# Second and third attention of an eight-layer kernel in other forms: scores in four column groups, a running maximum, and rounding on one engine

## The edit

In the second attention the score matmuls write four groups of 32 PSUM partitions, one batch of every four in each, so that four sums over 4 batches stand side by side; ScalarE copies them to SBUF and a matmul with a 0/1 matrix (`pick`) adds the groups. The mix is made the other way round: the attention is the stationary operand, 32 columns wide, the context the moving one, 512 columns at once, again in four groups; two copies, eight transposes and two more copies bring it into the layout of the next product. Gamma, beta and the gates are multiplied ahead of time, so that behind the norm there are one multiplication and one addition a tile, and the two tiles go through the turn and the projection one after the other. In the third attention both halves of a unit are rounded on POOL; VectorE makes, for each half, scores times the negative step into a scratch tile with a running minimum, the second half starting from the first half's result. So the first half's exponential is taken against the first half's maximum, and the factor between the two maxima comes from an exponential of one column on ScalarE; it goes into POOL's rounding as its scale and into the sum at the end. VectorE copies the first half of the turned levels, ScalarE the second. Two additions elsewhere wait on another semaphore.

```diff
+            GROUPS = 4
+            WIDE = P // GROUPS
+            DEEP = BATCH // GROUPS
+            attT = take([H, WIDE])
+            pick = take([ROWS])
...
+            mixed = carve(C, wide_at, C_WORDS)([H, DEEP, P])
+            sums_by_group = gatedT.rearrange("p k t -> p (k t)")[:, 0:H * P]
+            shift = xnT[:].rearrange("p k t -> p (k t)").rearrange("p (t c) -> p t c", t=T)
+            Q, Q2, GB, ST, OB, GT, PR = 0, 1, 2, 3, 0, 3, 1
+            MIXED, TURNED_MIXED = (4, 0), (1, 2)
...
-                vs.mark(nc.vector.tensor_tensor(masked, ps[0:ROWS, ST, 0:H * P].rearrange("p (h t) -> p h t", h=H), decay, ALU.mult))
+                vs.mark(nc.vector.tensor_tensor(masked, ps[0:ROWS, ST, H * P:2 * H * P].rearrange("p (h t) -> p h t", h=H), decay, ALU.mult))
...
                 keys_steps(vs, UNITS - 1)
+                eng.wait_ge(cm, 2)
+                nc.vector.tensor_copy(mixed[:, 1, :, :].rearrange("p k c -> p (k c)"), ps[:, MIXED[1], :]).then_inc(cc_v, 1)
                 keys_vector(vs, UNITS - 1)
-                for n in range(KB * VCH):
-                    values_largest(vs, n)
+
+                eng.wait_ge(copied, GATES_COPIED)
+                vs.mark(nc.vector.tensor_tensor(shift, gates, beta.unsqueeze(1).broadcast_to([P, T, D]), ALU.mult))
...
-                vs.mark(nc.vector.tensor_tensor(nrm, nrm, gamma.unsqueeze(1).broadcast_to([P, T, D]), ALU.mult))
-                vs.wait()
-                vs.mark(nc.vector.tensor_tensor(nrm, nrm, beta.unsqueeze(1).broadcast_to([P, T, D]), ALU.add))
-                vs.wait()
-                eng.wait_ge(gc, 1)
-                nc.vector.tensor_tensor(gated, nrm, gates, ALU.mult).then_inc(gated_made, 1)
-                eng.wait_ge(pr, 1)
-                nc.vector.tensor_tensor(x_res[:], x_res[:], both(PR), ALU.add).then_inc(x_done, 1)
+                    vs.mark(nc.vector.tensor_scalar(nrm[:, t, :], ps[:, OB, t * D:(t + 1) * D], gn_mv[:, t, 0:1], gn_rstd[:, t:t + 1],
+                                                    ALU.subtract, ALU.mult))
+                    vs.wait()
+                    vs.mark(nc.vector.tensor_tensor(nrm[:, t, :], nrm[:, t, :], gates[:, t, :], ALU.mult))
+                    vs.wait()
+                    nc.vector.tensor_tensor(gated[:, t, :], nrm[:, t, :], shift[:, t, :], ALU.add).then_inc(gated_made, 1)
+                for n in range(VCH, KB * VCH):
+                    values_largest(vs, n)
+                for t in range(T):
+                    eng.wait_ge(pr, t + 1)
+                    last = nc.vector.tensor_tensor(x_res[:, t, :], x_res[:, t, :], ps[:, PR + t, 0:D], ALU.add)
+                last.then_inc(x_done, 1)
...
+                nc.scalar.activation(gates, both(GB), ACT.Relu).then_inc(copied, 1)
+                eng.wait_ge(made, SUMS_MADE)
+                nc.scalar.activation(sums_by_group, ps[:, ST, 0:H * P], ACT.Copy).then_inc(copied, 1)
                 keys_scalar(ss, 6, True)
...
+                eng.wait_ge(cm, 1)
+                nc.scalar.activation(mixed[:, 0, :, :].rearrange("p k c -> p (k c)"), ps[:, MIXED[0], :], ACT.Copy).then_inc(cc, 1)
+                for h in range(H):
+                    eng.wait_ge(cm, 3 + h)
+                    nc.scalar.activation(cT[:, h, :].rearrange("p (g k s) -> p g k s", g=GROUPS, k=DEEP),
+                                         ps[:, TURNED_MIXED[h], :].rearrange("p (k g s) -> p g k s", k=DEEP, g=GROUPS)[:, :, :, 0:ROWS], ACT.Copy
+                                         ).then_inc(cc, 1)
+                keys_copy(ss, 6, 1)
...
                 for h in range(H):
-                    for b in range(BATCH):
-                        m = nc.tensor.matmul(ps[0:ROWS, ST, h * P:(h + 1) * P], q2T[:, h, b * ROWS:(b + 1) * ROWS],
-                                             ctxT[:, h, b * P:(b + 1) * P], start=b == 0, stop=b == BATCH - 1)
-                m.then_inc(sm, 1)
+                    for k in range(DEEP):
+                        for g in range(GROUPS):
+                            b = k * GROUPS + g
+                            wide = min(WIDE, TOK - b * ROWS)
+                            m = nc.tensor.matmul(ps[g * WIDE:g * WIDE + wide, ST, h * P:(h + 1) * P], q2T[:, h, b * ROWS:b * ROWS + wide],
+                                                 ctxT[:, h, b * P:(b + 1) * P], start=k == 0, stop=k == DEEP - 1, skip_group_check=True)
+                m.then_inc(made, 1)
                 turn_staged(5, 0)
+                eng.wait_ge(*decay_in)
+                eng.wait_ge(copied, SUMS_COPIED)
+                nc.tensor.matmul(ps[0:ROWS, ST, H * P:2 * H * P], pick, sums_by_group, start=True, stop=True).then_inc(sm, 1)
                 turn_staged(5, 1)
+                keys_project(7)
                 eng.wait_ge(att, 1)
                 for h in range(H):
                     m = nc.tensor.transpose(ps[:, ST, h * ROWS:(h + 1) * ROWS], att_[:, h, :], ident[0:ROWS, 0:ROWS])
                 m.then_inc(att_tr, 1)
-                keys_project(7)
-                eng.wait_ge(gc, 1)
+                turn_staged(6, 0)
+                eng.wait_ge(copied, GATES_COPIED)
 
                 eng.wait_ge(att_cp, 1)
                 eng.wait_ge(*ctx_in)
                 for h in range(H):
-                    for b in range(BATCH):
-                        if b == 0:
-                            turn_staged(6, h)
-                        m = nc.tensor.matmul(ps[:, CC, h * TOK + b * ROWS:h * TOK + (b + 1) * ROWS], ctx_nat[:, b, h * P:(h + 1) * P],
-                                             attT[:, h, :], start=True, stop=True)
-                m.then_inc(cm, 1)
-                eng.wait_ge(cc, 1)
+                    for g in range(GROUPS):
+                        m = nc.tensor.matmul(ps[g * WIDE:(g + 1) * WIDE, MIXED[h], :], attT[:, h, :], ctx_nat[:, g * DEEP:(g + 1) * DEEP, h * P:(h + 1) * P],
+                                             start=True, stop=True)
+                    m.then_inc(cm, 1)
+                turn_staged(6, 1)
+                for h in range(H):
+                    eng.wait_ge((cc, cc_v)[h], 1)
+                    for k in range(DEEP):
+                        m = nc.tensor.transpose(ps[:, TURNED_MIXED[h], k * P:(k + 1) * P], mixed[:, h, k, :], ident[:])
+                    m.then_inc(cm, 1)
+                eng.wait_ge(cc, 1 + H)
                 for t in range(T):
                     for h in range(H):
                         m = nc.tensor.matmul(ps[:, OB, t * D + h * P:t * D + (h + 1) * P], cT[:, h, t * P:(t + 1) * P], wh[:, h, :],
                                              start=True, stop=True)
                 m.then_inc(om, 1)
-                turn_staged(7, 0)
-                eng.wait_ge(gated_made, 1)
-                for kb in range(KB):
-                    for t in range(T):
-                        m = nc.tensor.transpose(ps[:, GT, kb * TOK + t * P:kb * TOK + (t + 1) * P], gated[:, t, kb * P:(kb + 1) * P], ident[:])
-                m.then_inc(g_tr, 1)
+                for t in range(T):
+                    eng.wait_ge(gated_made, t + 1)
+                    for kb in range(KB):
+                        m = nc.tensor.transpose(ps[:, GT + t, kb * P:(kb + 1) * P], gated[:, t, kb * P:(kb + 1) * P], ident[:])
+                    m.then_inc(g_tr, 1)
+                    if t == 0:
+                        turn_staged(7, 0)
+                for t in range(T):
+                    eng.wait_ge(g_cp, t + 1)
+                    for kb in range(KB):
+                        m = nc.tensor.matmul(ps[:, PR + t, 0:D], gatedT[:, kb, t * P:(t + 1) * P], wo[:, kb, :],
+                                             start=kb == 0, stop=kb == KB - 1)
+                    if t == 0:
+                        m.then_inc(pr, 1)
+                m.then_inc(pr, 1)
                 turn_staged(7, 1)
-                eng.wait_ge(g_cp, 1)
-                for t in range(T):
-                    for kb in range(KB):
-                        m = nc.tensor.matmul(ps[:, PR, t * D:(t + 1) * D], gatedT[:, kb, t * P:(t + 1) * P], wo[:, kb, :],
-                                             start=kb == 0, stop=kb == KB - 1)
-                m.then_inc(pr, 1)
...
+            scaled = hi([HALF], BF16)
+            START = 3.0e38
...
-            def rounded(eng, engine, n, share):
-                eng.wait_ge(em, HALVES * (n + 1))
-                x = ex[:, n % EXS, SHARES[share]]
-                engine.tensor_scalar(x, x, LEVELS, MAGIC_LOW, ALU.mult, ALU.add).then_inc(nm[share], 1)
-
-            def copied(eng, n, half):
-                eng.wait_ge(tt, HALVES * n + half + 1)
+            def rounded(gs, n):
+                eng = gs.eng
+                h, j = divmod(n, T)
+                eng.wait_ge(fm, n + 1)
+                gs.mark(nc.gpsimd.tensor_scalar(first[:, j, h:h + 1], less_first[:, j, h:h + 1], LEVELS, 0.0, ALU.mult, ALU.add))
+                gs.wait()
```

(184 more changed lines are left out.)

35 lines of the change are left out of this document (16 added, 19 removed).

## The program it belongs to

```python
# second attention (its inputs: x normalised, k = v = ctx; 2 heads of 128)
Q = einsum('bshd,hde->bshe', xh, Wh); K = ...(kh, Wh); V = ...(vh, Wh)
scores = einsum('bshe,bthe->bhst', Q, K) / sqrt(128)
A = maximum(abs((scores * decay[None]).sum(axis=0)), 1.0)     # summed over the batch
O = einsum('hst,bthe->bshe', A, V).reshape(b, s, dim)
Y = (O - mean(O)) / sqrt(var(O) + 1e-3) * gamma + beta
x = x + (relu(x_n @ wg) * Y) @ wo
# third attention (16 heads of 16, all 2048 context rows as keys)
q, k, v = quantised to 127 levels (q, k by row and head, v by column)
attn = softmax(q @ k.T)                                       # by row
s = max(attn, axis=-1) / 255; attn = clip(round(attn / s), 0, 255) * s
x = x + (attn @ v) @ Wp + bp
```

## Where the time went without the edit

| what | before |
|---|---|
| median of 3 executions (lowest, highest) | 617.35 us (617.18, 617.95) |
| the profiled execution's own time | 618.44 us |
| its span, slowest core | 616.7 us |
| busy share of PE, DVE, ACT, POOL | 77%, 66%, 49%, 32% |
| chain that ended last: DVE, PE, ACT, POOL | 45%, 37%, 5%, 4% |
| its largest line | DVE L1364, 11% |
| rounding on DVE (L1319), on POOL (L1319), each x32 | 1059 ns, 1045 ns |

### Its profile

One profiled execution on the slowest core, in us unless ns is written; L12 is line 12 of the kernel. 1 busy time (PEld: TensorE's weight loads), 2 busy tenths in 40 slices (PEclk: granted clock), 3 DMA queues, 4 the chain that ended last, 5 costly groups with the idle time before them and its releaser, 6 DMA issues.

```text
span 616.7 us, 9830 instructions; the slowest of 8 cores (609.7 to 616.7 us)
## 1 busy us (share of the span) xinstructions
PE 477.2 (77%) x3791; PEld 343.7 (56%) x3791; DVE 409.1 (66%) x775; ACT 301.1 (49%) x601; POOL 200.3 (32%) x208
## 2 busy tenths in 40 slices
PE   2698579998866927367887787679898989957996
PEld 1354468877753312225555555436664958946885
DVE  2563567765626999369999998286952326325996
ACT  2354324633310022169999999546665345313441
POOL 2000526532200350012232223077866320023772
PEclk9999689999857978659999999589999999986998
DMA  8980000008500000890000000000007003000000
GB/s 226 272 270 1 1 0 1 2 1 267 214 0 1 0 1 0 282 335 7 2 2 2 3 3 2 0 0 1 2 18 273 1 18 136 2 1 0 2 0 18
DMA packets 6981, 36.45 MB, mean 59 GB/s; under 512 B 2101, under 2 KB 3173, under 8 KB 4888
## 3 DMA queue, kind: packets, MB, share of 16 engines
q1 hardware_dynamic: 6936, 35.83, 18.1%
HBM read 35.57 MB, written 0.26 MB: 58 GB/s over the span
## 4 chain that ended last, share of the span: by engine, by line
DVE 45%; PE 37%; ACT 5%; POOL 4%; issue 4%; DMA 3%; SPq 1%; DVEq 0%; POOLq 0%; ACTq 0%
DVE arena_c L1364 11%; PE ps L363 5%; DVE arena_a L1319 4%; DMA arena_c<-in_a_bv 3%; PE ps L1155 3%; DVE arena_c_r L536 2%; PE ps L2071 2%; PE ps L2078 2%; PE ps L2033 2%; PE ps L1227 2%; DVE xn L168 2%; PE ps L629 2%; DVE arena_c L1366 1%; PE ps L1024 1%; DVE arena_a L929 1%
## 5 line engine op out<-in xcount | busy, mean ns | idle before, releaser
L1412 ACT ACTIVATE arena_a<-ps,arena_c 128x1024 f32<-128x1024 f32 x64 | 77.1, 1205 | 9.2 <-DVE arena_c L1366 7.6
L1364 DVE TENSOR_REDUCE arena_c<-ps 128x1 f32<-128x1024 f32 x64 | 75.1, 1208 | 4.2 <-PE ps L1456 4.1
L363 PE MATMUL ps<-arena_c_r 128*128 128x256 f32 (+1 forms) x378 | 69.4, 326 | 0.9 <-DVE arena_c_r L536 0.9
L1319 POOL TENSOR_SCALAR arena_a<-arena_a 128x1024 f32<-128x1024 f32 x32 | 33.5, 1045 | 103.2 <-ACT arena_a L1412 103.2
L1456 PE MATMUL ps<-arena_c 128*128 128x512 bf16 x128 | 41.4, 410 | 27.0 <-ACT arena_a L1412 25.8
L363 PEld LDWEIGHTS ps<-arena_c_r 128*128 128x128 f32 x378 | 54.4, 203 | 6.1 <-DVE arena_c_r L536 1.1
L149 POOL TENSOR_SCALAR var_e<-bn_mv 128x2 f32<-128x2 f32 x8 | 1.5, 191 | 158.5 <-DVE bn_mv L161 158.5
L1466 PEld LDWEIGHTS ps<-ident_hf,arena_a 128*128 128x128 f16 x512 | 31.6, 101 | 25.6 <-issue 22.7
L1466 PE MATMUL ps<-ident_hf,arena_a 128*128 128x128 f16 x512 | 41.0, 225 | 2.7 <-ACT arena_c L1327 2.7
L1327 ACT ACTIVATE arena_c<-ps 128x512 f32<-128x512 f32 x64 | 38.0, 594 | 4.4 <-PE ps L1466 4.4
L1319 DVE TENSOR_SCALAR arena_a<-arena_a 128x1024 f32<-128x1024 f32 x32 | 33.9, 1059 | 0.0
(11 more groups left out here) (313 smaller groups left out, 1147.6 us busy)
## 6 DMA issues: line engine op xcount, KB each, us to landing
arena_a<-in_m_wa SPq DMA_DIRECT2D x1, 2176.0 KB, 11.1
arena_a<-in_m_wb SPq DMA_DIRECT2D x1, 2176.0 KB, 16.9
arena_b<-in_m_w SPq DMA_DIRECT2D x1, 2176.0 KB, 9.1
ctxT<-in_ctxT SPq DMA_DIRECT2D x1, 2048.0 KB, 11.7
arena_a<-in_m_wa SPq DMA_DIRECT2D x1, 2048.0 KB, 21.9
arena_a<-in_m_wb SPq DMA_DIRECT2D x1, 2048.0 KB, 29.1
arena_a<-in_m_w SPq DMA_DIRECT2D x1, 2048.0 KB, 32.0
arena_a<-in_ctx SPq DMA_DIRECT2D x1, 2048.0 KB, 10.6
```

The costliest lines, as they stand in the source:

```text
L363: m = nc.tensor.matmul(to, a, b, start=start and n == 0, stop=stop and n == 2, **kw)
L1319: engine.tensor_scalar(x, x, LEVELS, MAGIC_LOW, ALU.mult, ALU.add).then_inc(nm[share], 1)
L1364: vs.mark(nc.vector.tensor_reduce(mx[:, m1 % 2, half:half + 1], score(m1, half), axis=AX.X, op=ALU.max))
L1412: nc.scalar.activation(part(n, half, ex), score(n, half), ACT.Exp, scale=sq[:, j, h:h + 1], bias=bias[:, n % 2:n % 2 + 1], accum_out=sums[ ...
```

## Timing with the edit

The edit saved 3.3% of the run time.

| | before | after |
|---|---|---|
| median (lowest, highest) | 617.26 us (616.55, 617.95) | 596.53 us (595.42, 599.00) |
| ratio, 95% interval | | 0.967, 0.9638 to 0.9702 |
| profiled execution, its span | 618.44, 616.7 us | 595.42, 593.5 us |
| second attention, median of the 8 cores | 49.2 us | 35.3 us |
| feed-forward layer behind it | 58.4 us | 58.6 us (58.1 to 62.1) |

A layer's length here is the time from the first statistics of its norm to those of the next layer, read from each core's trace, as the median of the cores. The second attention gave 13.9 us, the third 9.8 us. In some executions the cores of one die run at a lower granted clock and take some per cent longer; the ratios compare executions without this.

The account below looks back on a forecast made before the run. The prediction took VectorE and ScalarE, both full, to bound the third attention's loop, and scores and mix to lie on the second's chain; 8 + 4 + 5 = 17 us saved gave 601 us, range 592 to 612.

Parts of the forecast that it names:

- 12 us for the third attention: Third attention: 8 us saved over 32 units of the loop, about 4 us from last bias to last product copy.
- 5 for the second: Second attention: 5 us counted as gain from scores, mix and shorter norm, after what copies, summing matmul and turns give back.
- The loop of two units that TensorE's order closes: Third attention: turn, scores, products, turn, scores put at about 6.6 us, so 3.3 to 3.4 us per unit.
- VectorE and ScalarE are both full, so taking work from them saves it: Third attention's loop: with work moved, VectorE needs some 3.3 us, ScalarE 3.2 us, POOL about 2.3 us.
- A loop of 4.0 us through POOL, the strongest way to a slower kernel: Third attention: all rounding on POOL closes a loop with turns and next scores, giving about 621 us; slower 0.10.
- Column groups bring scores and mix to 2 to 3 us: Second attention: four overlapping column groups bring scores (7.09 us) and mix (6.76 us) to 2 to 3 us each.
- Copies, summing matmul and turns give back 5 of the 9 us: Second attention: the copies, summing matmul and eight turns give back about 5 us of the 9 from column groups.
- 1 us for the norm: Second attention: the shorter norm gives about 1 us.
- feared the key units as a limit: Second attention: the key quantisation interleaved there may become the limit; no size given.

## Looking back

### Why the prediction was right in time and half right in cause

The kernel fell from 617.26 to 596.53 us; 601 us was forecast, 592 to 612. The main cause of the outcome is in the second attention, which fell from 49.2 to 35.3 us (median of the cores), and there the mix, made the other way round and in four column groups: with the old mix alone put back, that layer took 44.3 us, 9.0 more, and the kernel 10.4 us more. The third attention gave the other 9.8 us. Moving the rounding alone gave 0.5 of them, and moving it in the new order with one maximum over both halves lost 6.5; what the running minimum gives without the moved rounding, or without the new order, was not shown. That the total came so near is partly luck: the forecast had 12 us for the third attention and 5 for the second, against 9.8 and 13.9, and the feed-forward layer gave 2.1 back on the core that ended last.

- **Third attention, 12 us forecast (8 in the loop, 4 at its end): 9.8 measured.** The loop of two units that TensorE's order closes was put at 6.6 us and measured 6.87, so 3.44 us a unit instead of 3.3 to 3.4, and 5.9 us saved; the end fell by 3.5 us. The sum was right in kind. The mis-sized terms are small: a running minimum of 1.31 us plus a read of 0.08, and the waits between the steps of the loop.
- **"VectorE and ScalarE are both full, so taking work from them saves it": this step failed as the reason.** That they were full is right, VectorE was busy 39.6 and ScalarE 38.1 of 40 us in the loop before. But with the rounding and the copy moved and nothing else, the layer took 153.4 us against 153.9: VectorE then had idle time, and a loop of VectorE and TensorE took the place of its load at 3.56 us a unit (3.62 before): second maximum, copy of the first turned half, turn of the second half into the same bank, next scores, next second maximum. With the move and the new order but one maximum over both halves, it took 160.4 us. Engine load gives a bound; in these kernels the period came from the longest loop of waits, and the change's order needs the exponential to start after one half.
- **A loop of 4.0 us through POOL, the strongest way to a slower kernel: it did not appear.** Rounding with a factor from memory took POOL 1.12 us against 1.05, and POOL was busy 27.9 of 40 us in the loop, so it had room.
- **Column groups bring scores and mix to 2 to 3 us: right, and better.** 1.96 us for the scores (7.09 before) and 1.92 us for the mix. The Trainium skill, "TensorEngine Tiling (Array Packing)", section "Theoretical Speedup", gives up to 4 times for a dimension of at most 32; the trace shows 7.09 / 1.96 = 3.6 for the scores.
- **"Copies, summing matmul and turns give back 5 of the 9 us": this term was mis-sized, and with the price of the old mix it made the second attention 13.9 us instead of 5.** From the end of the mix to the statistics of its norm 165.3 - 161.6 = 3.7 us pass, against 176.9 - 174.0 = 2.9 before: 0.8 us given back on the side of the mix, and even there VectorE's other work came last, since the product that the statistics read had ended at 164.7 us. And the old mix was worth more than the 6.76 us that the chain showed for it, since half of it hid in a wait: put back alone, it ran 9.0 to 11.4 us on the eight cores, at a granted clock that fell from 1.00 to 0.50 while it ran. At the full clock its two halves would take 7.4 us (3.70 each in the kernel before), so by estimate form and clock share the gain, 5.5 us and up to 4.
- **Why the old mix is slow, as far as the rows tell**: it loads 128 x 128 of the context as weights for 16 columns of output; 32 records took 3.70 us at the full clock, 0.116 us each. The Trainium skill, "TensorE: Matmul & The Clock Gate", section "LDWEIGHTS (loading the stationary operand)", gives a load as its columns over 1.2 in ns, 107 ns for 128 columns; the trace agrees within a tenth at the full clock. At a granted clock of 0.50 a record took 6.95 / 32 = 0.217 us. The new form holds 32 columns of attention and streams 512 of context. Turning the product round without the groups was not tried. By estimate it would have gained little: elsewhere in the kernel before, 12 records of 512 columns over the whole width took 5.42 us at the full clock, so 16 would take 7.2 us, near the old form's 7.4; in four groups they took 1.92.
- **Scores**: put back alone, they cost 2.4 us of the layer, not the 5.1 by which they are longer. With the new scores TensorE waits 2.61 us for turned keys behind them instead of 1.21, and its next products take 1.95 to 3.63 us on the eight cores (3.39 at a granted clock of 0.53 on the core that ended last) instead of 1.95 at 1.00. Together with the old mix they cost most cores nothing more (44.5 us against 44.3), since the mix itself then ran faster on these, 9.1 to 9.6 us.
- **The order of the key units and the norm**: with old scores and old mix the layer took 44.5 us against 49.2, so these gave 4.7 us (3.1 on the three cores whose mix was as slow as with the old mix alone), where the forecast had 1 us for the norm and feared the key units as a limit. From the norm's statistics to the layer's end it went from 11.1 to 9.3 us, 1.8 us, so the rest would be the order; the two were not tried apart. The key units do stand on the chain of waits now, from 149.3 to 154.8 us, but did not make the layer longer.
- **Given back**: the feed-forward layer behind took 58.4 us (median of the cores) before and 58.1 to 62.1 after. On the core that ended last it took 60.5. Its last products ran there at a mean granted clock of 0.68, where before it was 1.00; TensorE's timeline before and after:

```profile
238.94 5.42 PE L1016 MATMUL ps<-arena_b,xnT 128*128 128x512 f32 x12
...
225.78 7.91 PE L1058 MATMUL ps<-arena_b,xnT 128*128 128x512 f32 x12
```

That took 2.1 us of the gain there, and was not forecast.

What stays open: why the clock falls at different times from core to core in the feed-forward layer and in the old mix, how the 4.7 us split, what the new mix would give in the old order of work, where half of the old one was hidden, and which of running minimum and new order the third attention could do without.

### What to carry to other kernels

A step's length on the chain of waits is not its cost: look for the rest of its records that ran in someone else's wait, and for the clock they ran at, before pricing its removal. When two engines are full, moving work off them helps only as far as the next loop of waits is shorter; write out each loop, order by order, with the unit that each step belongs to, since a profile puts a wait down to whatever ended last, and that can be the work of another unit. In this kernel the product with few output columns gained most, when the few became the stationary side in column groups and the long side streamed.

### What the runs showed of the hardware that was not expected

- VectorE's rounding of 128 x 1024 float32 in SBUF took 1085 ns (median) in the kernel before, where POOL's own rounding of the other half ran during about half of it; the two of 32 during which POOL did not round took 683 and 684 ns. With the first half rounded on VectorE by a factor from memory, mostly while POOL did not round, it took 749 ns. POOL took 1045 ns either way.
- Four column groups ran the scores at 3.6 times one group's pace (1.96 us against 7.09).
- With VectorE rounding the first half and ScalarE's copies in another order, the granted clock in the third attention's loop was 0.76 between 310 and 350 us, where the change had 1.00, and the eight transposes of a half took 1.01 us in one unit and 0.61 in the next.
